# A four-block graph network: batch 1's first load and transposes, and Z, moved in the opening turn

## The diff under test

Batch 1's rows are issued on ScalarE's queue at the place of adjacency 0, and adjacency 0 on SyncE's queue at the place of batch 1's rows. Batch 1's input transposes, and the ScalarE step that evicts them, stand behind batch 0's four logits and sigmoids. In turns 1 to 13 (the first pair), Z stands behind Y, and both halves of Y's transposes stand behind the first logits chunk. The order from the second pair on is as before.

```diff
-                def q_and_z(n):
+                def q_product(n):
...
                     mm(M[:, 0:N], wqT[:, l, :], x_of(n)[:], start=True, stop=True)\
                         .then_inc(q_done, 1)
+
+                def z_product(n):
+                    l = layer_of(n)
                     if n:
                         pe.wait_ge(z_ready, n)
...
-                    q_and_z(n)
+                    q_product(n)
+                    if p >= 1 or n == 0:
+                        z_product(n)
...
                     if n:
                         y_sum(n - 1)
+                    if p == 0 and n:
+                        z_product(n)
...
-                    if k == 0:
+                    if p >= 1 and k == 0:
                         input_transpose(LANES * p + 1, "TR")
...
-                    if n:
+                    if p >= 1:
                         pe.wait_ge(qT_ready, n + 1)
                         y_transpose(n - 1, 0)
-                    logits(n, 0)
-                    if n:
+                        logits(n, 0)
                         y_transpose(n - 1, 1)
+                    else:
+                        logits(n, 0)
+                        if n:
+                            y_transpose(n - 1, 0)
+                            y_transpose(n - 1, 1)
                     logits(n, 1)
...
                     logits(n, 3)
 
+                    if n == 0:
+                        input_transpose(1, "TR")
...
# SyncE's queue
-                load_x(1)
+                load_adjT(0)
...
# ScalarE's queue
-                act.dma_start(adjT[0][0][0:P], adjT_rows[0]).then_inc(adjT_loaded[0], 16)
+                act.dma_start(X[:, 1], x_rows[1]).then_inc(x_loaded[1], 16)
...
# ScalarE
-                    if k == 0:
+                    if p >= 1 and k == 0:
                         input_out(LANES * p + 1)
...
                     sigmoid(n, 3)
+                    if n == 0:
+                        input_out(1)
```

## What the kernel has to compute

```python
x = layernorm_relu(x)
for l in range(7):
    x0 = x
    q = x @ W_attn[l].T + b_attn[l]
    s = jax.nn.sigmoid(jnp.einsum('bid,bjd->bij', q, x))
    s = (s + eps_eye) * adj              # diagonal of adj set to 1
    s = s / jnp.sum(s, axis=-1, keepdims=True)
    x = jnp.einsum('bij,bjd->bid', s, x)
    x = jax.nn.relu(x @ W0[l].T + b0[l])
    x = jax.nn.relu(x @ W1[l].T + b1[l])
    x = x + x0
```

## Where the time went without the edit

| what | value |
|---|---|
| time, median of 3 runs | 1468.15 us (1468.04 to 1469.37) |
| profiled execution: its time, its span | 1469.57 us, 1467.7 us |
| TensorE busy (matmuls) | 1430.4 us, 97% |
| VectorE, ScalarE, GpSimd busy | 62%, 56%, 12% |
| first mask of batch 0 starts | 23.75 us |
| first Y product starts | 28.15 us |
| Q product of turn 2 starts | 38.07 us |
| granted TensorE clock in 12 to 16, 16 to 20, 20 to 24, 24 to 28 us | 1.00, 0.78, 0.50, 0.87 |
| DMA in the same four stretches | 117, 220, 171, 181 GB/s |

### Profiler output for the unedited kernel

How to read it: one execution, slowest core, us unless ns; L and a number is a source line. 1 busy time by engine, 2 the same in 40 slices (tenths; PEclk the granted TensorE clock), 3 DMA queues, 4 the chain that set the end, 5 groups by cost and what they waited for, 6 DMA issues and landing times.

```text
span 1467.7 us, 23493 instructions
## 1 busy us (share of the span) xinstructions
PE 1430.4 (97%) x8764; PEld 1061.3 (72%) x8764; DVE 911.7 (62%) x2790; ACT 827.7 (56%) x1438; POOL 177.1 (12%) x229
## 2 busy tenths in 40 slices
PE   5999999999999999999999999999999999999987
PEld 3666767776777777777777777777777777777777
DVE  3566656657665666666666566665666666555673
ACT  2444447554667456664467645766457564667552
POOL 2002100101111010111011111110111110010122
PEclk9999999999999999999999999999999999999999
DMA  5300100022001210112001120002201011011011
GB/s 165 121 2 1 49 22 2 1 70 82 1 29 43 71 47 1 36 62 75 22 2 35 63 97 0 24 13 73 86 1 36 19 64 63 1 36 44 20 62 29
DMA packets 44749, 61.34 MB, mean 42 GB/s; under 512 B 2112, under 2 KB 43998, under 8 KB 44638
## 3 DMA queue, kind: packets, MB, share of 16 engines
q1 hardware_dynamic: 43845, 58.78, 11.6%
q10 hardware_dynamic: 793, 1.07, 0.2%
HBM read 55.54 MB, written 4.10 MB: 41 GB/s over the span
## 4 chain that ended last, share of the span: by engine, by line
PE 95%; DVE 3%; issue 1%; DMA 0%; ACT 0%; POOL 0%; POOLq 0%; DVEq 0%; ACTq 0%
PE Y L398 27%; PE L L388 25%; PE M L415 7%; PE Z L377 7%; PE M L372 7%; PE M L407 3%; PE L L475 3%; PE L L566 3%; PE L L466 2%; PE L L517 1%; PE L L508 1%; PE L L430 1%; PE L L444 1%; PE L L550 1%; PE L L562 1%
## 5 line engine op out<-in xcount | busy, mean ns | idle before, releaser
L388 PE MATMUL L<-qT,xT 128*125 128x500 f32 x896 | 434.3, 585 | 0.0
L398 PE MATMUL Y<-zaug,S 125*125 125x129 f32 x3584 | 415.4, 273 | 0.0
L398 PEld LDWEIGHTS Y<-zaug,S 125*125 125x125 f32 x3584 | 405.7, 187 | 0.0
L1356 DVE TENSOR_TENSOR S<-S,adjT 125x500 f32<-125x500 f32 x448 | 303.3, 695 | 157.1 <-ACT S L1036 150.3
L1036 ACT ACTIVATE S<-L 125x500 f32<-125x500 f32 x448 | 253.2, 586 | 49.9 <-PE L L388 49.7
L1363 DVE SCALAR_TENSOR_TENSOR ysum<-zaug,Y 125x258 f32<-125x258 f32 x224 | 94.9, 424 | 260.6 <-PE Y L398 260.6
L388 PEld LDWEIGHTS L<-qT,xT 128*125 128x125 f32 x896 | 150.4, 188 | 103.3 <-issue 87.5
L1043 ACT ACTIVATE tT<-M,b 128x500 f32<-128x500 f32 x112 | 75.8, 677 | 197.0 <-PE M L407 197.0
L377 PEld LDWEIGHTS Z<-w0T,xT 128*125 128x125 f32 x896 | 116.2, 189 | 52.3 <-issue 52.3
L889 POOL TENSOR_TENSOR rstd<-var_eps,neg_half 125x4 f32<-125x4 f32 (+2 forms) x72 | 76.1, 1057 | 643.4 <-DVE var_eps L1302 391.4
L1026 ACT ACTIVATE qT<-M,bq 128x500 f32<-128x500 f32 x112 | 75.7, 676 | 96.1 <-PE M L372 96.1
(11 more groups left out here) (236 smaller groups left out, 1443.7 us busy)
## 6 DMA issues: line engine op xcount, KB each, us to landing
adjT<-in_adjT SPq DMA_DIRECT2D x17, 976.6 KB
adjN<-in_adj SPq DMA_DIRECT2D x16, 976.6 KB
adj<-in_adjT SPq DMA_DIRECT2D x14, 976.6 KB
X<-in_x SPq DMA_DIRECT2D x16, 250.0 KB
out_x<-X SPq DMA_DIRECT2D x14, 250.0 KB
adjT<-in_adjT ACTq DMA_DIRECT2D x1, 976.6 KB
w1g<-in_w1g SPq DMA_DIRECT2D x1, 640.0 KB
w2g<-in_w2g SPq DMA_DIRECT2D x1, 640.0 KB
```

The lines of the kernel that those rows point to most:

```text
L388: mm(LOGIT[c], x_of(n)[:, chunk(c)], qT[:], start=True, stop=True)\
L398: ins = mm(y_out(ic), S[:, jc, chunk(ic)], zaug[a][:, jc, :], start=(jc == 0), stop=(jc == C - 1))
L1356: tt(S[:, c, :], S[:, c, :], adjT[m % LANES][m // LANES % 2][0:P, c, :], ALU.mult).then_inc(S_ready, 1)
```

## Forecast, written ahead of the run

TensorE was taken to bound the kernel at 97% of the span; 5.1 us from the opening, 1.15 us from the first turn and 1.6 us from the first pair's others sum to 7.9 us, giving 1460.3 us, 8 in 10 between 1457.5 and 1464.5.

## Timing with the edit

The edit saved 0.73% of the run time.

The kernel takes 1457.76 us (median of 4 runs, 1457.66 to 1458.09) against 1468.43 us before (4 runs, 1468.04 to 1469.37): a ratio of 0.9927, 95% interval 0.991 to 0.9944, so 10.67 us less. The profiled execution took 1458.09 us, its span is 1456.2 us, and TensorE is busy 1426.3 us (98%).

What follows compares the result with a forecast made beforehand.

Steps and rivals of the forecast that it cites:

- The opening: TensorE's 5.29 us gap before batch 1's transposes: logits follow Z sooner, 5.1 us remain after the moved transposes' cost.
- the logits' earlier start: Batch 0's logits in the opening: they can follow Z at 15.00 us instead of 21.35, 6.35 us sooner.
- the moved transposes and their eviction: Before the second Q product: transposes about 0.5 us, eviction 0.59 us standing open, with handovers about 1.2 us.
- The first turn: TensorE's wait for yn in the first turn: Z behind Y gives VectorE time, so 1.15 us go.
- The other turns of the first pair: TensorE's waits for yn in the first pair's other turns: 1.6 us summed go with Z behind Y.
- The two transfers named as limits: Adjacency 0 expected by 18.95 us; layers' weights, complete at 31.25, just free for turn 2's Q near 31.8, perhaps 1 us lost.
- The strongest way to slower: Adjacency 0 queues behind the small loads, landing near 30 us; Y at 33.9 instead of 28.15, about 1471 us; slower: 0.03.

## Looking back

### Why the prediction was right, and which of its terms were off

A turn is one layer of one batch, 112 in all; a lead is how much sooner a turn's Q product starts than in the kernel before, read from one profiled execution of each kernel.

The main cause of the measured 10.67 us is the one forecast: TensorE's idle stretch of 5.29 us in the opening, in which batch 0's logits stood in program order behind transposes that waited for batch 1's rows. With the two loads swapped and the transposes moved behind the logits, and every later turn in its old order, the kernel took 1461.78 us against 1468.72 us beside it, and its lead is 6.4 to 6.5 us from turn 2 to the last turn. The second cause is Z behind Y in turns 1 to 13: that reordering alone took 1464.26 us against 1468.72 us, with a lead of 4.62 us at turn 14. Together the lead is 9.79 us at turn 14 and still 9.79 us 97 turns later.

The prediction said 1460.3 us, with 1457.5 to 1464.5 as its range. The causes were right and two terms were too small, the opening's and that of the later turns. The measured 1457.76 us lies 0.26 us inside the low edge; runs of the kernel before alone spread over 4.4 us, so that it fell inside is partly luck.

- **The opening, forecast at 5.1 us of lead at the second Q product: 5.80 us measured.** The mechanism was right: logits at 15.00 us, the first Y at 21.58 us where about 22 was forecast. The forecast took the logits' earlier start, 6.35 us, less 1.2 us for the moved transposes and their eviction (the 0.5 us that it names for the transposes must be within the 1.2, or the sum does not give 5.1). In the traces the logits start 6.14 us sooner, at 15.00 instead of 21.14 us, and the moved step costs 1.32 us. What the forecast put at nothing is that the logits themselves got quicker: 4.32 us from their start to the next product instead of 5.30. That is 6.14 + 0.98 - 1.32 = 5.80 us. The reason is TensorE's clock: in the old kernel the granted clock was 0.50 (the lower level, 1.2 GHz) from about 18.2 to 25 us, after TensorE had idled from 15.0 us. With products that do nothing filling that gap in the old kernel, TensorE was at the upper level from about 17.5 us on; its lead came to 2.37 us and its time to 1465.41 us against 1468.72 us. So the clock by itself gives over a third of the opening's gain by the traces (2.37 of 6.43 us) and about half by the times (3.31 of 6.94 us), and the wait must go for the rest. The Trainium skill (TensorE: Matmul & The Clock Gate, "What's actually happening") says that "the default state is throttled, and activity releases the throttle"; the trace agrees, with 0.61 granted on average behind the gap and 1.00 when it was filled.
- **What each half of the opening change gives was not said, and is only partly settled.** In their traces batch 1's transposes moved without the swapped loads have a lead of 2.33 us, the swapped loads without the transposes 2.48 us, and both together 6.43 us. With the transposes alone TensorE still idles 1.75 us for the late rows, and its clock falls to 0.51 behind that; with the loads alone it idles 2.14 us, and the logits take 5.94 us. Only with both does it work through. But each of the two traces shows one of the longer executions of its kernel. By the median times the transposes alone gain 2.66 us, the loads alone 4.56 us and both 6.94 us. That the transposes alone fall short of both is shown; how far the loads alone do is open, and so is whether the halves together give more than their sum.
- **The first turn, forecast at 1.15 us: 0.92 us, and for another reason.** That wait was put down to Z standing ahead of Y. It came from GpSimd: its sums of the final bias run from 31.25 us, when the last weights land, and the normalization beside them took 1.45 us instead of 0.48. With the opening moved and Z still ahead of Y, the normalization is done before that, and the wait is 0.18 us. With the opening left and Z behind Y, the normalization still takes 1.50 us.
- **The other turns of the first pair, forecast at 1.6 us together: 3.4 us by turn 11, 3.1 us at turn 14.** This is the worst sized term. The idle time of the transposes' matmuls was taken for the whole cost, 0.18 us a turn. Most turns fall from 10.55 to 10.2 us, because yn is the operand that TensorE loads as weights, and while yn was late that load could not run under the logits: the logits' start to the transposes' start took 1.18 us, and takes 0.84 us with yn early. The Trainium skill (the same page, "Step-by-step: what each phase is for") says that TensorE can pull a weight load ahead of matmuls in flight; here the load starts 0.42 us ahead of its matmul when yn is early and together with it when yn is late. Two turns gained more, 0.80 us (turn 5) and 0.68 us (turn 7): the Q products behind them had waited 0.48 and 0.20 us for the residual sum on VectorE, a wait that the forecast did not count and that is gone as well. That Z's place does all this, and not the four transposes in a row, the whole change with Y's transposes split around the first logits chunk as before shows: most turns take 10.2 us there too, and the kernel 1457.21 us.
- **The two transfers named as limits allowed what was forecast.** GpSimd could start on adjacency 0 at 16.79 us, where it was expected by 18.95. Turn 2's Q product began at 31.35 us, where 31.8 was forecast, released by the later layers' weights; 0.24 us of idle time stand ahead of it. With Y's transposes split, the opening ran 1.15 us quicker still, and that Q product then waited 1.31 us, until 31.27 us.
- **Why the parts do not add up.** The leads of the two parts at turn 14, 6.43 and 4.62, are 11.05 us, and the whole has 9.79. Of the 1.26 us, 0.78 are gone by turn 2, whose Q product the weights hold. The other 0.48 go in turn 2, which lasts 10.65 us instead of 10.17; in it a mask takes 1.51 us instead of 0.68 beside GpSimd's bias sums.
- **The strongest way to slower did not come**: adjacency 0 was not held up behind the small loads.
- **About 0.9 us of the 10.67 are not in that lead.** Behind the last Q product the old kernel's profiled execution took 93.7 us and the new one's 92.1 us with the same work, with a mean granted clock of 0.95 and 0.97; with the opening changed alone it took 90.4 us at 1.00. So the difference goes with the clock there. Why the clock fell more often in one execution than in another was not tried, and that the change has no part in it is not shown.

### What to carry to other kernels

In a kernel that one engine bounds, work that needs nothing of the late data goes ahead of the wait for it, and the late data's load goes ahead of larger ones; measure both together, since either alone may leave an idle stretch (1.75 and 2.14 us here) that can also cost the clock. When a late operand is one that TensorE loads as weights, read the weight load's row too: the matmul's idle time shows only part of its wait. A lead won in an opening can be taken back at the next transfer that the order has not moved, as 1.15 us were here at the later layers' weights, so look for that transfer first. And where executions of one kernel differ by more than the effect, as both halves of the opening did here, one trace does not tell what the kernel gains.

### What the runs showed of the hardware

- The granted clock of the record is no sure reading in the opening. It says 1.00 from 15.00 to 16.7 us of the kernel after, yet the weight loads of its logits start 0.83 us apart (15.84 and 16.67), and 0.42 us apart in later turns: the lower and the upper level. With the loads swapped alone it says 1.00 throughout the opening, with passes 0.83 us apart until about 23 us.
- The same instructions, up to the second Q product, began to run at the upper spacing at different moments, about 17 us in the profiled execution of the whole change and about 14.5 us in that with Y's transposes split: that product started at 20.64 and at 19.49 us.
- VectorE and GpSimd hindered each other: masks of 0.68 us took 1.5 us beside GpSimd's sums, and two such sums took 2.5 to 3.3 us. The Trainium skill (SBUF — State Buffer, "SBUF: two separate sides") says that the two share a port pair that one of them holds for a whole instruction, among others when a VectorE instruction has two SBUF inputs and GpSimd's reads SBUF; the masks and the sums are such instructions, and the stretched masks agree.
- Batch 1's rows landed 2.8 to 4.3 us earlier (13.60 us with the whole change and 12.11 with the opening alone, against 16.40 us) when they were issued 0.56 us earlier, at 1.69 us, and ahead of the adjacency on the other queue. The adjacency, almost four times as large, landed at 16.5 to 16.6 us in the four traces with the swap and at 15.9 to 16.2 us in the four without it.
